# A recommender tower with a compressed interaction network: second quad's layer-0 tiles at other groups of the first quad, and three loads on another queue

### Which function is being tuned?

```python
# x: (B, 39, 16) embeddings of 39 sparse fields, gathered from 39 tables; B = 1024
def _cin_forward(x, weights, biases):
    x0 = x; xk = x; outs = []
    for idx, s in enumerate([128, 128, 128]):
        w = weights[idx].reshape(39, fk, s)          # fk: 39, 128, 128
        out = jnp.einsum('bid,bjd,ijs->bsd', x0, xk, w) + biases[idx][None, :, None]
        outs.append(out); xk = out
    return jnp.sum(jnp.concatenate(outs[1:], axis=1), axis=-1)
h = jnp.concatenate([_cin_forward(...), dense_ctx], axis=1)
h = jnp.maximum(h @ W_top1 + b_top1, 0.0)
h = jnp.maximum(h @ W_top2 + b_top2, 0.0)
y = h @ W_top3
```

### What does the change do?

In the first quad the seven layer-0 tiles of the second quad are at groups 16, 19, ..., 34 instead of 1, 6, ..., 31. VectorE makes their products in the second (tiles 0, 1, 2), third (3, 4, 5) and fourth block (6) of the first quad; before, it made tiles 0 and 1 ahead of the first quad, 2 and 3 in the first block and 4, 5 and 6 in the second. ScalarE copies v one group after the last tile, so at group 35 instead of 32. Of the first quad's own seven `pairs` loads, tiles 1, 3 and 5 are issued by ScalarE, behind its rounding of the layer-1 weights.

```diff
+L0_FIRST = {16 + 3 * n: n for n in range(TILES)}
...
             load_fields(0, 0)
-            for tile in range(TILES):
+            for tile in range(0, TILES, 2):
                 load_pairs(0, tile)
...
-                    if at in L0_AT and not last:
-                        layer0(q + 1, L0_AT[at])
+                    l0_at = L0_FIRST if n == 0 else L0_AT
+                    if at in l0_at and not last:
+                        layer0(q + 1, l0_at[at])
...
             nc.scalar.activation(w1h[:], w1raw, ACT.Copy).then_inc(w1h_ready, 1)
+            act.wait_ge(xt_stored, STORED)
+            for tile in range(1, TILES, 2):
+                src = bass.AP(tensor=xt_dram.tensor, offset=tile * DT * POINTS,
+                              ap=[[POINTS, F], [POINTS, DT], [1, QPOINTS]])
+                act.dma_start(pairs[0:ROWS, tile, :], src).then_inc(pairs_in[tile], 16)
...
-                    if at == max(L0_AT) + 1 and not last:
+                    if at == max(L0_FIRST if n == 0 else L0_AT) + 1 and not last:
                         keep_v(q + 1, 1 - par)
...
-                    if c < 2 and ahead > 0:
+                    if n == 0:
+                        for tile in ((), (0, 1, 2), (3, 4, 5), (6,))[c]:
+                            product(q + 1, 1 - par, tile)
+                    elif c < 2 and ahead > 0:
                         product(q + 1, 1 - par, 2 * c + 2)
                         product(q + 1, 1 - par, 2 * c + 3)
-                    if c == 1 and ahead > 0:
-                        product(q + 1, 1 - par, 6)
+                        if c == 1:
+                            product(q + 1, 1 - par, 6)
...
             split_v(0, 0)
-            for tile in range(2):
-                product(1, 1, tile)
 
             quad(0, 0, 0)
```

### Where does the old version spend its time?

How to read it: one execution, slowest core, us unless ns; L and a number is a source line. 1 busy time by engine, 2 the same in 40 slices (tenths; PEclk the granted TensorE clock), 3 DMA queues, 4 the chain that set the end, 5 groups by cost and what they waited for, 6 DMA issues and landing times.

```text
span 1344.5 us, 22673 instructions
## 1 busy us (share of the span) xinstructions
PE 1282.5 (95%) x5072; PEld 931.5 (69%) x5072; DVE 1102.4 (82%) x1957; ACT 1157.1 (86%) x4186; POOL 469.3 (35%) x386
## 2 busy tenths in 40 slices
PE   0799999999999999999999999999999999999998
PEld 0477777777777777777787777777777777777553
DVE  2499999999868999999958999999967999999800
ACT  1599999999869999999959999999968999999812
POOL 7775333344431334444412444443313440000000
PEclk9899999999999999999999999999999999999999
DMA  6532122222212222222212222222211222111000
GB/s 176 155 101 61 53 57 67 67 62 60 60 24 63 68 67 55 63 63 60 61 33 62 59 60 61 66 59 60 62 46 48 61 61 64 57 36 35 0 1 0
DMA packets 60217, 79.86 MB, mean 59 GB/s; under 512 B 12859, under 2 KB 25936, under 8 KB 60156
## 3 DMA queue, kind: packets, MB, share of 16 engines
q1 hardware_dynamic: 46504, 72.91, 17.9%
q0 software_dynamic: 11264, 2.70, 2.8%
q10 hardware_dynamic: 2388, 3.60, 0.9%
HBM read 74.00 MB, written 5.12 MB: 59 GB/s over the span
## 4 chain that ended last, share of the span: by engine, by line
PE 58%; DVE 28%; issue 6%; ACT 5%; POOL 1%; DVEq 1%; DMA 1%; SPq 0%; ACTq 0%
DVE m L593 15%; PE pt L318 12%; PE pt L320 11%; PE pt L319 11%; PE pv L302 9%; DVE m L574 8%; PE px L339 5%; PE pg L328 4%; ACT m L464 4%; DVE xd L601 3%; DVE vl L563 1%; PE px L294 1%; POOL looked L270 1%; PE pt L415 1%; PE pt L351 1%
## 5 line engine op out<-in xcount | busy, mean ns | idle before, releaser
L464 ACT ACTIVATE m<-pt,x 128x128 f32<-128x128 f32 x3968 | 1078.3, 429 | 90.5 <-PE pt L320 71.0
L270 POOL DMA_INDIRECT looked<-tables_dram,idx_now x330 | 432.3, 1310 | 626.8 <-DMA xt_dram<-looked 531.9
L318 PE MATMUL pt<-w1h,vh 128*128 128x512 f32 (+1 forms) x1280 | 631.1, 493 | 17.4 <-DVE vl L563 13.5
L593 DVE TENSOR_TENSOR m<-m 128x2048 f32<-128x2048 f32 (+3 forms) x512 | 592.4, 1157 | 14.7 <-DVE m L574 0.5
L320 PE MATMUL pt<-w1h,vl 128*128 128x512 f32 (+1 forms) x1280 | 499.3, 390 | 0.0
L319 PE MATMUL pt<-w1l,vh 128*128 128x512 f32 (+1 forms) x1280 | 498.5, 389 | 0.0
L574 DVE SCALAR_TENSOR_TENSOR m<-pt,x,m 128x128 f32<-128x128 f32 x1024 | 287.4, 343 | 114.4 <-PE pt L320 110.5
L318 PEld LDWEIGHTS pt<-w1h,vh 128*128 128x128 f32 x1280 | 240.9, 188 | 132.0 <-issue 54.9
L319 PEld LDWEIGHTS pt<-w1l,vh 128*128 128x128 f32 x1280 | 242.0, 189 | 96.7 <-issue 50.3
L320 PEld LDWEIGHTS pt<-w1h,vl 128*128 128x128 f32 x1280 | 240.9, 188 | 52.1
L302 PE MATMUL pv<-pairs,w 117*128 117x512 f32 x448 | 231.0, 599 | 10.8 <-DVE pairs L557 10.8
(11 more groups left out here) (38 smaller groups left out, 187.6 us busy)
## 6 DMA issues: line engine op xcount, KB each, us to landing
pairs<-xt_dram SPq DMA_DIRECT2D x224, 234.0 KB
fields<-xt_dram SPq DMA_DIRECT2D x32, 234.0 KB
looked<-tables_dram,idx_now POOLq DMA_INDIRECT x330
xt_dram<-looked SPq DMA_DIRECT2D x64, 53.6 KB
xrow<-xt_dram SPq DMA_DIRECT2D x32, 78.0 KB
xt_dram<-looked SPq DMA_DIRECT2D x32, 48.8 KB
pairs<-wt_dram SPq DMA_DIRECT2D x2, 512.0 KB
w<-w_dram ACTq DMA_DIRECT2D x1, 409.5 KB
```

Of the source, the lines that this page charges most:

```text
L270: nc.gpsimd.indirect_dma_start(out=looked[:, par, n, :], out_offset=None, in_=t["tables"], in_offset=bass.IndirectOffsetOnAxis(ap=rows[:, ...
L318: pe.matmul(out, vh[:, par, pts], w1h[:, cols], start=True, stop=False)
L464: ins = nc.scalar.activation(m[:, c % 2, leaf(i), :], pt[:, n % BANKS, k * S:(k + 1) * S], ACT.Copy, scale=x[:, par, c, i:i + 1])
L593: nc.vector.tensor_tensor(out, a, e, ALU.add).then_inc(summed, 1)
```

### How fast was the old version?

| what | value |
|---|---|
| median of 3 runs | 1343.75 us (1343.56 to 1353.91) |
| the profiled execution's own time | 1346.7 us |
| its span | 1344.5 us |
| TensorE (PE) busy | 1282.5 us, 95% |
| ScalarE (ACT) busy | 1157.1 us, 86% |
| VectorE (DVE) busy | 1102.4 us, 82% |
| granted TensorE clock, stretch 40 to 50 us | 0.77 |
| granted TensorE clock, stretch 60 to 120 us | 1.00 |

### What was expected?

VectorE sets the pace late in the first quad, TensorE afterwards. -8 + 1.4 + 1.7 + 1.5 + 4.5 is about +1 us, or +2 with half a slow stretch; forecast 1345.5 us, range 1339.5 to 1349.5.

### Faster or slower?

The kernel needs nearly the same time, 0.36% more.

The changed kernel took 1349.74 us (median of 22 runs, 1347.79 to 1352.84); the kernel before took 1344.49 us in the same rounds (22 runs). The ratio is 1.0036, 95% interval [1.0026, 1.0047]: slower by about 5 us, a small loss that is clear of the noise. Some executions of the kernel before, six of 35 in the experiments, took about 1354 us at a lower granted clock; they stay in the ratios and intervals, which they widen, while the medians hardly move. The profiled execution took 1351.9 us by its own time, with a span of 1349.7 us; before it was 1346.7 and 1344.5.

What follows compares the result with a forecast made beforehand.

Steps and rivals of the forecast that it cites:

- The loads: At the start: splitting the first quad's loads over two queues brings about nothing, 0 to 0.5 us gained.
- The gain at the tenth group: First quad: without TensorE's stop at the second group, VectorE's tenth scaling starts near 50.5 instead of 58.50, 8 us gained.
- The waits: First quad: late tiles stop TensorE, so VectorE waits about 1.7 us at group 19 and 1.5 us at group 29.
- two products moved into VectorE's busy stretch: First quad: two products VectorE did while waiting now fall in its busy time, 2 x 0.69 = 1.4 us lost.
- the chain from the last product to the split of v: From group 34: last product, last layer-0 tile, group 35 and copy of v follow one another, 4.5 us lost.
- half a slow stretch: First quad, after TensorE's new stop: half a half-speed stretch makes the loss at the split of v +2, not +1 us.
- The prediction's own way to be clearly slower: Each new TensorE stop is followed by a half-speed stretch, 1.5 us each, giving 1350 us; slower by over 1%: chance 0.02.
- The shift stays: Behind the second quad's split of v both kernels are alike and TensorE is the limit, so the shift of +1 to +2 remains.

### Why the prediction had the side right and the size wrong

The prediction said 1345.5 us, 1.75 us above before, in a range of 1339.5 to 1349.5, and within 1%. The measured medians are 1349.74 and 1344.49 us, a loss of 5.25 us: on the side it named, within 1%, and three times the size. The ratio of 1.0036 on the 1343.75 us that it started from is 1348.6, inside the range; the median itself lies 0.24 us above its top.

**The main cause.** In the first quad VectorE makes the products of tiles 0, 3 and 6 only when TensorE, which works in the written order, already stands before them. TensorE stops 4.08, 2.09 and 3.63 us, and behind two of the stops it ran at the lower of its two levels, 1.2 GHz (a tile's two matmuls took 2.04 us instead of 1.02; the granted clock was 0.50 from 59.5 to 64.5 us and from 85.5 to 91.6). With every product made one block earlier, and all else as in the changed kernel, no such stop was left and the kernel took 1337.96 us, 7.0 us less than before. With the stops kept and filled with idle matmuls the clock stayed at 1.00 and it took 1346.68 us, so about 3 us of the loss is the clock by the medians; the two traces put it at 5.0 us by the end of the second quad, and why the medians show less was not settled. The Trainium skill, "TensorE: Matmul & The Clock Gate", Part 1, has it that the throttled state is the default and that activity releases it; the filled stops agree.

**The loads (put at 0 to 0.5 us gained): wrong in sign.** The step that failed was to read the small idle times put down to the loads as all that the loads could cost. Before, the first product followed the split of the weights at 30.50 without a wait; the fourth and fifth tiles landed 0.88 us apart (33.00 and 33.88), which puts the first near 30.4, an estimate. So its landing was hidden with little to spare, and it is the tile that everything waits for. With three loads issued by ScalarE from 23.68 on, ahead of SyncE's first at 25.10, VectorE waited 1.48 us for it, until 31.81, though SyncE had issued it no later than before (25.09). In all four traces with the two queues there was such a wait (1.38 to 1.61 us), in neither of the two with one queue. With the loads alone changed the median was 1.5 us above before's. The Trainium skill, "DMA: Bandwidth & Descriptors", "Issuing engines are not separate DMA queues", says that DMAs of several issuing engines run on the same 16 DMA engines and interleave, so that only issue time is saved. That would make the first tile share with the three; the traces agree in the delay, but a run with ScalarE's loads issued behind the first tile was not tried.

**The gain at the tenth group: about right.** Without the stop at the second group VectorE's scaling of the tenth was to start 8 us earlier. It came at 51.54 instead of 58.50, 7.0 us, or 8.7 counted from the later start of layer 1.

**The waits: right in mechanism, and the sum close in part by luck.** Against the 8 us the prediction set two products moved into VectorE's busy stretch (1.4 us), its waits at groups 19 and 29 (1.7 and 1.5) and the chain from the last product to the split of v (4.5), so about 1 us lost. With the clock held at 1.00 the first quad took 1.47 us more than before. The waits were 2.09 and 2.19 us and the chain 4.35. But four products moved, not two, three of them outside the chain (about 2.0 us for the 1.4), and a gain of 8.65 us made up for that.

**The clock ("half a slow stretch", +1 us): the term that was mis-sized.** The prediction let only half a stretch at half speed count behind the new stops. Two of three stops were followed by a stretch of some 5 to 6 us at the lower level. The work in it was just what ScalarE and VectorE were waiting for, so it was not hidden: 3.89 us in the first quad (48.74 us from the first split of v to the second, against 44.85 with the stops filled) and 1.1 us more in the second (37.85 us, 36.71 with the stops filled). The prediction's own way to be clearly slower had the right mechanism: a stretch at half speed behind each stop, 1.5 us each, 1350 us in all.

**"The shift stays" (behind the first quad both kernels are alike): right up to the last quad.** From the third quad to the last the distance held at 8.2 us. It then shrank to 5.2, by 3.0 us in the final layers, which the change does not touch and whose time goes with the clock: without a half-speed stretch that tail took 104.2 us, in the trace of before, with a ten-us window at 0.54, 108.9, and in that of the changed kernel, with one at 0.85, 105.9. So the 8.2 us are the loss of this pair of traces up to the last quad, and the measured 5.25 us that of the medians. That the time came out as near to the predicted one as it did owes something to these 3.0 us, which no term of the prediction held. How much of the difference is a lasting effect of where the clock's stretches fall was not settled.

### What carries over to other kernels?

Moving a consumer later on an engine that works in order buys nothing if its producer moves with it: give the producer the idle time ahead, and leave the consumer where it never waits. A stop is priced with what follows it: add the half-speed stretch behind it if the next work is on the path. And before loads are spread over queues, ask which of them is waited for first, and what now travels beside it.

### What did the runs show of the hardware that had not been expected?

Matmuls whose results nobody reads, put into the stops (16, 7 and 14 of 512 columns), made the kernel about 3 us faster than leaving TensorE idle there, with a granted clock of 1.00 from 50 to 100 us. And the same final layers took 104.2 and 104.3 us in the two traces without a half-speed stretch there, and 105.9 to 108.9 us in the four with one: a difference of a few us between two single traces of this kernel can be that.
